# Recommendation tower: full-width one-hots from the first pair, first chunks table by table, batches turned one step ahead

### What is the reference?

```python
e = jnp.stack([tbl_0[ids[:, 0]], tbl_1[ids[:, 1]], ..., tbl_25[ids[:, 25]]], axis=1)
combined = jnp.concatenate([dense[:, None, :], e], axis=1)          # 512 x 27 x 128
inter = jnp.einsum('bfd,bgd->bfg', combined, combined)
iu, ju = jnp.triu_indices(27, k=1)
z = jnp.concatenate([dense, inter[:, iu, ju]], axis=1)
h = jnp.concatenate([z, dense], axis=1)
h = jnp.maximum(h @ W_top1 + b_top1, 0.0)                           # 607 -> 512
h = jnp.maximum(h @ W_top2 + b_top2, 0.0)                           # 512 -> 256
y = h @ W_top3                                                      # 256 -> 1
```

### What does the change do?

For the first two pairs each one-hot is made for both tables at once (1024 columns), where it was made in two halves. The first pair's row numbers come whole by ScalarE's queue; the other row numbers and tables on SyncE's queue close up. Tables 1 and 2 have no copy of their high part in PSUM any more: their low part reads the high part itself. In the pairs 1 to 4 the first three chunks (`FRONT`) go table by table, each waiting for its own table's low part; before, pair 1 went table by table throughout, and pairs 2 to 4 waited for both low parts. The turns of batches 0 to 5 and 12 to 16 move to other places in TensorE's list, and ScalarE's list follows for the late ones; the fillers change from 2 and 8 to 4 and 2.

```diff
-    WARM, LATE_WARM = 12, 8
+    FRONT = 3
+    IN_PSUM = [i for i in range(NL) if i not in (1, 2)]
+    WARM = 12
...
             sp.dma_start(ids_sb[:, :, :], gather_ids).then_inc(ids_in, 16)
-            pair_ids(0, slice(0, B))
             small_table(0, slice(0, HK))
             small_table(0, slice(HK, chunks[0]))
-            pair_ids(0, slice(B, 2 * B))
             small_table(1, slice(0, chunks[1]))
-            pair_ids(1, slice(0, 2 * B))
             small_table(2, slice(0, chunks[2]))
+            pair_ids(1)
             small_table(3, slice(0, chunks[3]))
...
+            act.dma_start(small_ids_sb[:, 0, :], on_all_rows(0)).then_inc(small_ids_in[0], 16)
             high_part(0, slice(0, HK))
             high_part(0, slice(HK, chunks[0]))
             high_copy(0)
-            both_parts(1)
-            both_parts(2)
-            both_parts(3)
+            high(1)
+            high(2)
+            high(3)
+            high_copy(3)
...
+            features(12)
             result(1)
-            features(12)
+            features(13)
             hidden1(2)
+            features(14)
             hidden2(2)
-            features(13)
             result(2)
-            features(14)
...
-                dve.wait_ge(hi_copied, i + 1)
+                if i in IN_PSUM:
+                    dve.wait_ge(hi_copied, IN_PSUM.index(i) + 1)
+                else:
+                    dve.wait_ge(hi_ready, i + 2)
...
-            dve.wait_ge(first_ids_in, 16)
-            for k in range(OH):
-                make_onehot(0, k, slice(0, B))
+            dve.wait_ge(small_ids_in[0], 16)
+            for k in range(CHUNKS[0]):
+                make_onehot(0, k, both_columns(0, k))
             low_part(0)
-            dve.wait_ge(small_ids_in[0], 16)
-            for k in range(OH):
-                make_onehot(0, k, slice(B, 2 * B))
             low_part(1)
-            low_part(2)
-            dve.wait_ge(small_ids_in[1], 16)
-            for k in range(OH):
-                make_onehot(1, k, slice(0, B))
-            low_part(3)
-            for k in range(OH):
-                make_onehot(1, k, slice(B, 2 * B))
-            for j in range(2, NJOB):
+            for j in range(1, NJOB):
...
+            def front_lookups(j):
+
+                if j >= 2:
+                    pe.wait_ge(lookup_stored, j - 1)
+                for of in range(2):
+                    pe.wait_ge(lo_ready, 2 * j + of + 1)
+                    for k in range(FRONT):
+                        lookup_chunk(j, k, of)
...
             first_lookups()
-            second_lookups(0)
+            front_lookups(1)
+            lookups(1, FRONT, CHUNKS[1])
             turn_rows(0)
-            second_lookups(1)
             turn_rows(1)
-            for j in range(2, NPAIR - 1):
-                lookups(j, 0, CHUNKS[j] // 2)
-                turn_rows(2 * j - 2)
-                lookups(j, CHUNKS[j] // 2, CHUNKS[j])
-                turn_rows(2 * j - 1)
-            lookups(4, 0, 5)
+            front_lookups(2)
+            lookups(2, FRONT, 5)
+            turn_rows(2)
+            lookups(2, 5, CHUNKS[2])
+            turn_rows(3)
+            front_lookups(3)
+            lookups(3, FRONT, 5)
+            turn_rows(4)
+            lookups(3, 5, CHUNKS[3])
+            turn_rows(5)
+            front_lookups(4)
+            lookups(4, FRONT, 6)
             turn_rows(6)
-            lookups(4, 5, CHUNKS[4])
+            lookups(4, 6, CHUNKS[4])
...
             layer2(1)
+            turn_rows(12)
             gram_chunk(2, 3)
             layer3(1)
-            turn_rows(12)
             gram_chunk(3, 0)
+            keep_busy(4)
             turn_pairs(2)
+            turn_rows(13)
             layer1(2)
+            gram_chunk(3, 1)
+            turn_rows(14)
             layer2(2)
-            turn_rows(13)
-            gram_chunk(3, 1)
+            gram_chunk(3, 2)
             layer3(2)
-            keep_busy(2)
-            turn_rows(14)
-            gram_chunk(3, 2)
-            keep_busy(LATE_WARM)
             turn_rows(15)
             turn_rows(16)
+            keep_busy(2)
             gram_chunk(3, 3)
```

More of the change, by code:

```diff
@@ L75, in onehots_made @@
     def onehots_made(j, k):
-        return onehots_before(j) + k + 1 + CHUNKS[0] + CHUNKS[1]
+        return onehots_before(j) + k + 1
     with ExitStack() as ctx:
@@ L119, in bass_dlrm_tower @@
             "ids_in", "x_in", "w1p_in", "w1d_in", "w2_in", "par_in"))
-        first_ids_in, first_half_in = sem("first_ids_in"), sem("first_half_in")
+        first_half_in = sem("first_half_in")
         row_ids_ready, x_stored = sem("row_ids_ready"), sem("x_stored")
@@ L161, in accumulator, with on_all_rows @@
             return bank(2 * (j % 2) + of)[:, 0:COLS[j]]
+        def on_all_rows(j):
+            return bass.AP(small_ids.tensor, small_ids[j:j + 1, :].offset, [[0, P], [1, 2 * B]])
         block = ctx.enter_context(nc.Block())
@@ L166, in _, with pair_ids @@
         def _(sp):
-            def pair_ids(j, columns):
+            def pair_ids(j):
                 if j >= RAW:
                     sp.wait_ge(onehot_made, onehots_made(j - RAW, CHUNKS[j - RAW] - 1))
[L171 to L174, removed]
+                sp.dma_start(small_ids_sb[:, j % RAW, :], on_all_rows(j)).then_inc(small_ids_in[j], 16)
             def small_table(i, ks):
@@ L195, in _ @@
             for j in range(2, NPAIR):
-                pair_ids(j, slice(0, 2 * B))
+                pair_ids(j)
                 small_table(2 * j, slice(0, chunks[2 * j]))
@@ L263, in high_copy @@
             def high_copy(i):
-                if i >= 1:
-                    act.wait_ge(lo_ready, i)
+                n = IN_PSUM.index(i)
+                if n >= 1:
+                    act.wait_ge(lo_ready, IN_PSUM[n - 1] + 1)
                 nc.scalar.copy(high_ps, table_sb[:, i % TAB, 0:OH, :].rearrange("p k d -> p (k d)")).then_inc(hi_copied, 1)
@@ L277, in store_lookups, with high @@
                 nc.scalar.copy(dst, src).then_inc(lookup_stored, 1)
-            def both_parts(i):
+            def high(i):
                 high_part(i, slice(0, chunks[i]))
-                high_copy(i)
+            act.dma_start(small_ids_sb[:, 0, :], on_all_rows(0)).then_inc(small_ids_in[0], 16)
             high_part(0, slice(0, HK))
@@ L291, in _ @@
                            xT[:, :, :].rearrange("d t (s q) -> d t s q", s=NS)).then_inc(x_stored, 1)
-            both_parts(4)
-            high_part(5, slice(0, chunks[5]))
+            high(4)
+            high_copy(4)
+            high(5)
             store_lookups(0)
@@ L297, in _ @@
             features(1)
-            both_parts(6)
-            high_part(7, slice(0, chunks[7]))
+            high(6)
+            high_copy(6)
+            high(7)
             store_lookups(1)
@@ L303, in _ @@
             features(3)
-            both_parts(8)
-            high_part(9, slice(0, chunks[9]))
+            high(8)
+            high_copy(8)
+            high(9)
             store_lookups(2)
@@ L373, in low_part @@
             def low_part(i):
-                dve.wait_ge(hi_copied, i + 1)
+                if i in IN_PSUM:
+                    dve.wait_ge(hi_copied, IN_PSUM.index(i) + 1)
+                else:
+                    dve.wait_ge(hi_ready, i + 2)
                 if i >= HB:
                     dve.wait_ge(onehot_used, onehots_before((i - HB) // 2 + 1))
+                high = high_ps if i in IN_PSUM else table_hi[:, i % HB, 0:OH, :].rearrange("p k d -> p (k d)")
                 last = nc.vector.tensor_tensor(table_lo[:, i % HB, 0:OH, :].rearrange("p k d -> p (k d)"),
                                                table_sb[:, i % TAB, 0:OH, :].rearrange("p k d -> p (k d)"),
-                                               high_ps.bitcast(F32), ALU.subtract)
+                                               high.bitcast(F32), ALU.subtract)
                 if chunks[i] > OH:
@@ L426, in _ @@
                 for k in range(CHUNKS[j]):
-                    if j < NPAIR and k == 3:
+                    if j < NPAIR and k == FRONT:
                         low_part(2 * j + 1)
@@ L551, in first_lookups @@
             def first_lookups():
[L553 to L557, removed]
+                for of, k in ([(0, k) for k in range(6)] + [(1, 0), (1, 1), (0, 6), (1, 2), (1, 3), (0, 7)]
+                              + [(1, k) for k in range(4, OH)]):
+                    if of == 0:
+                        if k in (0, HK):
+                            pe.wait_ge(hi_ready, 1 if k == 0 else 2)
+                        pe.wait_ge(onehot_made, k + 1)
+                    elif k == 0:
+                        pe.wait_ge(hi_ready, 3)
+                    lookup_product(0, k, table_hi, of)
                 pe.wait_ge(lo_ready, 1)
@@ L560, in first_lookups @@
                     lookup_product(0, k, table_lo, 0)
[L561 to L564, removed]
                 pe.wait_ge(lo_ready, 2)
```

(14 more changed lines are left out.)

### What did one profiled run look like?

How to read it: one execution, slowest core, us unless ns; L and a number is a source line. 1 busy time by engine, 2 the same in 40 slices (tenths; PEclk the granted TensorE clock), 3 DMA queues, 4 the chain that set the end, 5 groups by cost and what they waited for, 6 DMA issues and landing times.

```text
span 154.5 us, 3479 instructions
## 1 busy us (share of the span) xinstructions
PE 112.7 (73%) x1552; PEld 93.5 (61%) x1552; DVE 57.9 (38%) x111; ACT 49.6 (32%) x77; POOL 67.2 (43%) x71
## 2 busy tenths in 40 slices
PE   6988895795078660893579648579659987968794
PEld 6856674683065440893368437379539966947682
DVE  0797999934242518822700600061010053000600
ACT  3376965087001079402000103004302440441042
POOL 3778778777774757773720532700720000000000
PEclk9999999999759998579655987758996999999999
DMA  2999669899511111221110110100110000000000
GB/s 59 317 342 359 211 102 361 281 338 225 159 36 34 51 36 51 51 54 35 34 34 4 25 47 4 53 21 0 38 34 4 0 4 4 0 0 4 4 0 1
DMA packets 5363, 13.21 MB, mean 86 GB/s; under 512 B 1518, under 2 KB 1902, under 8 KB 5348
## 3 DMA queue, kind: packets, MB, share of 16 engines
q1 hardware_dynamic: 3300, 8.79, 17.5%
q0 software_dynamic: 2048, 4.20, 10.2%
HBM read 12.98 MB, written 0.00 MB: 84 GB/s over the span
## 4 chain that ended last, share of the span: by engine, by line
PE 43%; DVE 16%; issue 13%; another core or an unknown queue 12%; ACT 7%; DMA 5%; SPq 2%; ACTq 0%; DVEq 0%
PE gram_ps L548 10%; DVE onehot L393 9%; PE gram_ps L461 8%; PE mlp_ps L486 6%; PE mlp_ps L509 5%; DMA table_sb<-in_small_tables 5%; DVE table_lo L378 4%; PE tr_ps L447 3%; PE mlp_ps L483 3%; PE mlp_ps L548 3%; ACT table_hi L261 2%; ACT mlp_ps L267 2%; PE mlp_ps L541 2%; ACT featT L233 2%
## 5 line engine op out<-in xcount | busy, mean ns | idle before, releaser
L220 POOL DMA_INDIRECT rows<-in_gather_table,row_ids x64 | 66.4, 1037 | 45.0 <-PE tr_ps L447 20.8
L548 PE MATMUL gram_ps<-onehot,table_hi 128*128 128x512 f32 (+1 forms) x82 | 31.0, 409 | 14.7 <-DVE table_lo L378 8.4
L393 DVE TENSOR_SCALAR onehot<-small_ids_sb,row_no 128x512 fp32r<-128x512 int16 (+2 forms) x68 | 33.2, 546 | 20.1 <-PE gram_ps L548 8.2
L548 PE MATMUL gram_ps<-onehot,table_lo 128*128 128x512 f32 (+1 forms) x82 | 30.3, 401 | 1.9 <-issue 1.2
L461 PE MATMUL gram_ps<-featT 128*27 128x27 f32 x1024 | 18.3, 206 | 14.6 <-issue 11.6
L548 PEld LDWEIGHTS gram_ps<-onehot,table_hi 128*128 128x128 f32 x82 | 17.5, 215 | 18.7 <-DVE table_lo L378 9.3
L461 PEld LDWEIGHTS gram_ps<-featT 128*27 128x27 f32 x1024 | 14.2, 118 | 19.6 <-issue 15.5
L233 ACT COPY featT<-tr_ps 128x512 f32<-128x512 f32 (+2 forms) x17 | 9.9, 594 | 47.6 <-remote 30.6
L548 PEld LDWEIGHTS gram_ps<-onehot,table_lo 128*128 128x128 f32 x82 | 17.3, 213 | 6.9 <-issue 3.4
L347 DVE STREAM_TRANSPOSE gramT<-gram_ps 128x864 f32<-128x864 f32 x4 | 4.3, 1083 | 32.8 <-PE gram_ps L461 32.8
L378 DVE TENSOR_TENSOR table_lo<-table_sb,mlp_ps 128x1024 fp32r<-128x1024 f32 x10 | 12.1, 1214 | 7.8 <-ACT mlp_ps L267 4.9
(11 more groups left out here) (46 smaller groups left out, 84.3 us busy)
## 6 DMA issues: line engine op xcount, KB each, us to landing
table_sb<-in_small_tables SPq DMA_DIRECT2D x8, 512.0 KB
rows<-in_gather_table,row_ids POOLq DMA_INDIRECT x64, 2.5
small_ids_sb<-in_small_ids SPq DMA_DIRECT2D x4, 256.0 KB
w1p_sb<-in_w_pairs SPq DMA_DIRECT2D x1, 702.0 KB
table_sb<-in_small_tables SPq DMA_DIRECT2D x1, 640.0 KB
table_sb<-in_small_tables SPq DMA_DIRECT2D x2, 256.0 KB
w1d_sb<-in_w_dense SPq DMA_DIRECT2D x1, 512.0 KB
w_sb<-in_w SPq DMA_DIRECT2D x1, 512.0 KB
```

The source lines that it names most:

```text
L220: pool.indirect_dma_start(out=rows[:, g % RING, :], out_offset=None, in_=gather_table, in_offset=bass.IndirectOffsetOnAxis(ap=row_ids[:, g ...
L393: nc.vector.tensor_scalar(onehot[:, n % OH, columns], ids_of, row_no[:, k:k + 1], None, ALU.is_equal).then_inc(onehot_made, 1)
L548: return nc.tensor.matmul(accumulator(j, of), part[:, i % HB, k, :], onehot[:, n % OH, of * COLS[j]:(of + 1) * COLS[j]], start=first, stop ...
```

### How fast was the old version?

| what | value |
|---|---|
| time, median of three | 157.43 us |
| profiled execution, and its span | 156.26 us, 154.5 us |
| busy: TensorE, VectorE, ScalarE, GpSimd | 73%, 38%, 32%, 43% |
| chain that ended last, TensorE / VectorE / ScalarE | 43% / 16% / 7% |
| granted TensorE clock (share of 2.4 GHz), 30:40 / 40:50 / 60:70 / 90:100 / 120:130 us | 1.00 / 0.66 / 0.66 / 0.74 / 1.00 |
| first eight one-hots of 512 columns | 3.26 us, from 4.91 us on |
| three one-hots of 1024 columns | 2.06 us, from 24.81 us on |
| product of 512 columns, pitch, at 17 to 36 us / at 44 to 47 us | 0.23 us / 0.43 us |

### What was predicted before the run?

TensorE was taken to set the end, its lookups standing behind VectorE and ScalarE. Gains of 4, 2.5, 1.5 and 3.5 us summed to 11.5 us, less 2 us, giving 148 us, range 141 to 154 us.

### Did it help?

Faster: a run takes 2.3% less time than it did.

The changed kernel takes 156.25 us against 158.38 us before (medians of twelve runs each), a gain of 2.1 us, where 9.5 us were forecast. The ratio is 0.977, with an interval of 0.968 to 0.986: it is faster, but whether by over 2% is open. The profiled execution of the changed kernel took 157.73 us, 1.5 us above its median, so its span of 155.9 us isn't to be set against the 154.5 us of before.

What follows compares the result with a forecast made beforehand.

Steps and rivals of the forecast that it cites:

- The end: Kernel's end: three last-gram waits for just-turned batches go, 2 us; fewer fillers 1 us; turned-pairs wait half a microsecond; 3.5 us.
- The middle: TensorE's stops at the later table pairs: earlier batch turns save 4 us, first chunks table by table 2.5 us.
- the first of these gaps: ScalarE's gap of 10.81 us, coming after the turned batch was complete; not expected to go.
- the second, on which it counted: ScalarE stores batch 3 only at 55.04 us; turning it earlier should save 4 us of TensorE's 5.4 us stop.
- the 5.2 us stop: TensorE's stop ahead of pair 3: shortened by 2.5 us by taking the first three chunks from table 6 first.
- The start: First pairs of tables: eight full-width one-hots cost 5.5 us in place of 6.5 us, two copies leave; 1.5 us gained.
- The deduction: Taken off the summed gain: 2 us, because stops that go partly return as waits for late ScalarE and VectorE.
- the strongest way to the other side: Long ScalarE and VectorE gaps move onto the new order, middle gains nothing, and the clock falls at the end: 160 us.
- The other half: Over the last 15 us, thinner fillers let the clock fall to 1.2 GHz, costing about 6 us against 3.5 us gained.

### Why was the prediction wrong?

The change brought 2.1 us by the medians (158.38 to 156.25 us), and the forecast was 148 us, with 141 to 154 us as its range. The direction was right. The measured gain comes from the end of the kernel, its late turns and fewer fillers; the middle, on which 6.5 us were counted, gained nothing, because its stops are late releases of TensorE's work while GpSimd issues gathers, and not a matter of order.

- **The end, right in kind and undersized.** Forecast: the waits of the last grams for a batch turned just before them go, fillers shrink, 3.5 us in sum. With this late part alone added to the kernel before, the time fell from 158.0 to 152.8 us (ratio 0.960, 0.951 to 0.970), 5.2 us. It is the main cause of the measured gain. In the trace of the changed kernel the end is 4.9 us shorter. The stores' waits of 0.71, 0.71, 0.71 and 0.67 us came down to one of 0.23 us, 2.6 us in place of the 2 us counted for three of them; the fillers gave their 1 us; the wait for the turned pairs fell from 0.85 to 0.35 us. Another 0.5 us lies behind the last gram (11.7 to 11.2 us), where the last tile now turns its second third of the pairs ahead of the first third's layer products, a part of the change that the cut of the diff leaves out.

- **The middle, wrong: the step that failed.** The forecast read TensorE's stops in front of the fourth and fifth pair of tables, 5.2 and 5.4 us, as a matter of program order. It counted 2.5 us for taking the first chunks table by table, and 4 us because the third and fourth batch of gathered rows would be turned ahead of the fourth pair's products, so that their stores come some 10 us earlier. That move isn't in the change: both kernels turn the fourth batch right after the third pair's products, by 38.3 us, and the third batch came from 32.5 to 30.0 us. Nor were the stores late for their turns. Before, ScalarE stored the two batches at 48.57 and 55.04 us, 16 to 17 us after the turns had ended, because the semaphore that tells of a turn was raised only then; in the changed kernel it stored both from 51.42 us on, some 21 and 14 us after the turns. The forecast had set the first of these gaps aside, as one that comes after the turned batch was complete; the second, on which it counted, was of the same kind. So was the 5.2 us stop: it waited for VectorE, which made a one-hot at 41.5 us in a place that TensorE had used for the last time by 31.1 us. In the changed kernel the two stops are gone, but a slow stretch stands in their place, with TensorE at about one instruction in 0.7 us, and later a wait of 11.4 us for a store of lookups, whose products were done by 65.0 us and which ScalarE made only at 80.4 us. With the late part taken out of the changed kernel, the rest of the change gave a ratio of 0.999 (0.992 to 1.006): nothing.

- **What shows that it is the gathers.** With the gathers left out and the rows filled with zeros, the changed kernel took 107.9 us and the one before 113.6 us, some 44 to 48 us less than with them. The late stores and the slow stretch were gone, with weights and order of work as they were, and in both kernels each turn's release followed 0.01 us after its end. In the kernel before, TensorE's waits for low parts fell from 14.5 us to 3.6 us, and the fourth pair's products ended at the same time in both kernels. So the 5.2 and 5.4 us stops were not there to be had by order. Whether the new order would save more without the gathers stays open: the two runs were 5.7 us apart, little more than the late part's 5.2 us, but the changed kernel's start came some 3 us late in its run, and from the second pair's end to the fourth's it took 16.9 us against 19.3 us.

- **The unbroken run, shown for the releases and not for the time.** With each of the first twelve batches of gathers held until the one before had landed, the releases were 0.01 us behind the turns, ScalarE stored at once, and the first gram began 16.6 us earlier (64.6 us instead of 81.2 us). But the kernel took 163.7 us: TensorE waited 12.2 us for rows that came later, and where twelve gathers ran unbroken a release was 9.2 us late again. So the pauses took most of the hold-up away, and the kernel still became slower (ratio to the kernel before 1.037, 1.028 to 1.046; that of the changed kernel is 0.977).

- **The start, nearly right and without effect.** 1.5 us were counted for full-width one-hots and fewer copies. TensorE was 0.9 us ahead after the second pair and 2.8 us after the third, and 3.4 us behind at the end of the fourth.

- **The deduction, too small and half right.** 2 us were taken off in case the stops return as waits for late engines, and the strongest way to the other side was that these gaps move onto the new order. This half of it happened: the middle gained nothing. The other half, a lower clock at the end with fewer fillers, did not: the granted clock was 1.00 over the last 25 us with the late part alone.

What stays open: which part of a gather makes TensorE's releases late (its issue by GpSimd, its packets, or the semaphore updates of its landing), why TensorE slows to 0.7 us an instruction, why it takes some 30 us of gathers until the first slow stretch, and why late and early part together (0.977, 0.968 to 0.986) seem to gain less than the late part alone (0.960, 0.951 to 0.970). The gathers start 1.9 us later in the changed kernel (5.0 us instead of 3.1 us), behind the row numbers on ScalarE's queue; a run that put these back on SyncE's queue, three times at 154.4 to 154.6 us and once at 149.97 us, doesn't settle what that costs.

### What carries over to other kernels?

When several engines have long gaps that end at the same moment, look for what starts or stops then on an engine that seems busy with something else, before you price the gaps by program order. Check in the trace of before when the producer itself had finished, and in the old list whether the move that you count on isn't there already. Gaps marked "remote" or "issue", whose producer had been done for 16 us, didn't go away here when the producer came 2.4 us earlier. The quickest test is to leave the suspected stream out of the kernel before and after the change, and to compare the two again.

### What did the runs show of the hardware that was not expected?

A stream of 64 indirect gathers of 128 rows, 65 to 66 us of GpSimd's time and a mean DMA share of 0.12 from 45 to 117 us, cost 44 to 48 us of a kernel of 157 us. In the traces of the two kernels, none of TensorE's waits is put down to the rows. Between the profiled executions of the changed kernel with and without gathers (spans of 155.9 and 105.8 us), 18 us of the difference is TensorE's busy time (113.2 and 95.0 us, at mean granted clocks of 0.80 and 0.97), and 32 us is its idle time.

While the gathers ran back to back, TensorE's semaphore updates came up to 21.4 us after the end of the instruction that makes them (0.01 us without gathers). TensorE's slow stretches fell into GpSimd's gathers also later on: with gathers from 88.9 to 93.6 us and from 99.0 to 103.7 us, the gram products of the changed kernel came in groups of about five with idle times of 0.4 to 0.5 us, and one of 1.2 us, between 90 and 94.6 us and again between 100 and 104.7 us. The last gather's issue ended at 117.6 us, and the last of these groups at 118.6 us. One row of it, from the timeline of TensorE:

```profile
90.95 0.27 PE L460 MATMUL gram_ps<-featT 128*27 128x27 f32 x5 [0.49 <-issue]
```

GpSimd's busy time isn't the rows' arrival: an issue took 1018 ns on the mean, and the last gather's rows, the only ones whose landing the trace tells, landed 2.6 us after their issue began, 1.7 us after its record ended. The Trainium skill says so too (Perfetto Trace Analysis, "DMA Instruction — SWDGE (GPSIMD)"): such a record ends when the last descriptor is written, not when the data has moved. The trace agrees, with this 1.7 us.
